# Moving two small ScalarE jobs by one and two steps in the attention loop of a transformer layer

**Trace summary.** One profiled execution on the slowest core, in us unless ns is written; L12 is line 12 of the kernel. 1 busy time (PEld: TensorE's weight loads), 2 busy tenths in 40 slices (PEclk: granted clock), 3 DMA queues, 4 the chain that ended last, 5 costly groups with the idle time before them and its releaser, 6 DMA issues.

```text
span 211.0 us, 7951 instructions; the slowest of 8 cores (207.3 to 211.0 us)
## 1 busy us (share of the span) xinstructions
PE 183.4 (87%) x3379; PEld 129.1 (61%) x3379; DVE 147.6 (70%) x386; ACT 149.6 (71%) x254; POOL 106.4 (50%) x118
## 2 busy tenths in 40 slices
PE   0088789797998999499999999999989899999994
PEld 0055432332545766377776776766666689999994
DVE  0694358997888999479899898944234367777673
ACT  2155599999896999657777865878878846555561
POOL 8940046559999960799999989750000012400000
PEclk9999999999996999979999999999999999999999
DMA  5900361904453678383669869454433000000000
GB/s 113 254 22 2 74 82 39 129 2 99 126 124 78 154 159 233 84 218 88 181 140 192 222 160 299 130 128 112 115 108 103 0 5 3 2 3 12 5 0 12
DMA packets 15571, 21.15 MB, mean 100 GB/s; under 512 B 3312, under 2 KB 9712, under 8 KB 15088
## 3 DMA queue, kind: packets, MB, share of 16 engines
q1 hardware_dynamic: 14240, 15.99, 32.9%
q0 software_dynamic: 1152, 4.19, 7.0%
q10 hardware_dynamic: 144, 0.47, 1.2%
HBM read 14.69 MB, written 4.39 MB: 90 GB/s over the span
## 4 chain that ended last, share of the span: by engine, by line
PE 62%; DVE 17%; ACT 10%; issue 6%; ACTq 0%; DVEq 0%
PE psO L1466 12%; DVE mx L982 11%; PE psS L1380 8%; PE psM L1549 7%; PE psS L1420 6%; PE psS L1535 6%; PE psM L1332 4%; PE psS L1316 3%; PE psM L1285 2%; ACT ex L698 2%; PE psS L1303 2%; PE psO L1535 2%; PE psM L1535 1%; PE psS L1356 1%; ACT xn L793 1%
## 5 line engine op out<-in xcount | busy, mean ns | idle before, releaser
L793 ACT ACTIVATE xn<-psS 128x1024 f32<-128x1024 f32 x64 | 65.4, 1023 | 21.5 <-PE psS L1380 20.8
L982 DVE TENSOR_REDUCE mx<-psM 128x1 f32<-128x512 f32 x90 | 57.4, 683 | 8.5 <-PE psM L1332 7.5
L1332 PE MATMUL psM<-kst,qb 64*128 64x512 f16 x112 | 42.3, 396 | 3.3 <-DVE mx L969 1.9
L1466 PE MATMUL psO<-xn,V 128*17 128x128 f32 x1024 | 41.3, 280 | 0.1
L1420 PE MATMUL psS<-qb,kst 64*128 64x128 f16 x512 | 37.1, 221 | 0.0
L1380 PE MATMUL psS<-acur,pst 48*128 48x64 f16 x768 | 31.5, 194 | 3.7 <-issue 3.2
L1380 PEld LDWEIGHTS psS<-acur,pst 48*128 48x128 f16 x768 | 21.3, 96 | 14.1 <-issue 11.7
L1466 PEld LDWEIGHTS psO<-xn,V 128*17 128x17 f32 x1024 | 22.7, 97 | 7.9 <-issue 1.9
L1420 PEld LDWEIGHTS psS<-qb,kst 64*128 64x128 f16 x512 | 25.1, 97 | 0.1
L846 ACT ACTIVATE G<-psS,b1s 128x128 f32<-128x128 f32 x43 | 15.5, 368 | 10.0 <-PE psS L1535 5.3
L1549 PE MATMUL psM<-pst,hid 128*128 128x128 f32 x128 | 21.1, 289 | 0.7 <-DVE xs L1187 0.4
(11 more groups left out here) (210 smaller groups left out, 322.3 us busy)
## 6 DMA issues: line engine op xcount, KB each, us to landing
p_parts<-pp SPq DMA_DIRECT2D x7, 512.0 KB, 4.6
pst<-p_parts SPq DMA_DIRECT2D x12, 256.0 KB, 4.2
xs<-w POOLq DMA_DIRECT2D x4, 512.0 KB, 5.7
xT<-w POOLq DMA_DIRECT2D x4, 512.0 KB, 6.2
pst<-w SPq DMA_DIRECT2D x4, 512.0 KB, 4.5
kst<-pst SPq DMA_DIRECT2D x12, 128.0 KB, 4.4
pst<-p_parts SPq DMA_DIRECT2D x12, 128.0 KB, 3.4
xs<-x SPq DMA_DIRECT2D x4, 256.0 KB, 7.4
```

The lines of the kernel that those rows point to most:

```text
L793: nc.scalar.activation(ET[:, k % 2, :], psS[:, k % 2, :], ACT.Exp).then_inc(s["exps"], 1)
L982: nc.vector.reduce_max(mx[:, job.m:job.m + 1], max_banks[job.bank], AX_X).then_inc(s["mxused"], 1)
L1332: nc.tensor.matmul(out, qb[side, n, gr].rearrange("p z i -> p (z i)"), kst[side, gr, cols(c)], start=True, stop=True).then_inc(s["mxs"], 1)
L1466: ins = nc.tensor.matmul(psO[32 * r:32 * r + VW, a * P:(a + 1) * P], V[:, j, at, :], ET[:, k % 2, at * P:(at + 1) * P], start=j == 0 and a ...
```

**Old kernel.**

| What | Value |
|---|---|
| Time, median of 2 runs | 217.09 us (216.24 to 217.95) |
| Profiled execution, its own time | 212.82 us |
| Span of its slowest core | 211.0 us |
| TensorE matmul busy | 183.4 us (87%) |
| VectorE busy | 147.6 us (70%) |
| ScalarE busy | 149.6 us (71%) |
| Chain that ended last | PE 62%, DVE 17%, ACT 10%, issue 6% |
| Granted TensorE clock, median of each die | 0.999 and 0.988 |

**Reference program.**

```python
attn_scores = jnp.einsum('bihd,bjhd->bhij', q, k) / scale
relation_probs = jax.nn.softmax(logits, axis=-1)
bias = jnp.einsum('bijk,hk->bhij', relation_probs, logical_bias)
attn_scores = attn_scores + gate * bias
attn_weights = jax.nn.softmax(attn_scores, axis=-1)
out = jnp.einsum('bhij,bjhd->bihd', attn_weights, v).reshape(b, s, d)
return out @ Wo.T + bo
...
x = x + _L0_attn_ref(_layernorm(x, axis=-1), ...)
x = x + _L0_ffn_ref(_layernorm(x, axis=-1), ...)
```

**Change tried.** ScalarE copies a unit's outputs behind the second exponential of the next unit, and writes the top columns two steps behind the shift rows.

```diff
                 for k in range(STEPS):
                     n, j = divmod(k, T)
                     exps(k)
-                    if n > 0 and j == 0:
+                    if n > 0 and j == 1:
                         copy_outputs(n - 1)
                     if n > 0 and j == OUT_TRANSPOSE_AT - 1:
                         copy_transposed(n - 1)
                     if j == SHIFT_AT and n + 1 < UNITS:
                         shift_rows(n + 1)
-                        if n + 2 < UNITS:
-                            top_columns(n + 2)
+                    if j == SHIFT_AT + 2 and n + 2 < UNITS:
+                        top_columns(n + 2)
                     if k in beside:
                         step, *which = beside[k]
                         step(*which)
```

**Outcome.** New time over old: 1.0131, so slower.

| What | Before | After |
|---|---|---|
| Median | 217.63 us (10 executions) | 218.88 us (11 executions) |
| Ratio, 95% interval | | 1.0131 [1.0077, 1.0185] |
| Profiled execution, its own time | 212.82 us | 217.57 us |
| Span of its slowest core | 211.0 us | 215.8 us |

The kernel became 1.3% slower, 2.8 us of 217. The ratio leaves out executions in a slower state (one die over 1% longer at a lower clock, or the whole over 1.5% above the kernel's fastest execution), which the medians of the table include, so it differs from the ratio of the medians.

The account below looks back on a forecast made before the run. TensorE was taken to bound the attention loop, about 1.4 us per key step. 217.1 + 2.7 (three copy waits) - 0.2 (top columns), with a little absorbed by VectorE's backlog, gave 219.4 us, range 217.3 to 221.3.

Parts of the forecast that it names:

- main step: Attention loop, first product with V of a new unit: waits for the later output copy, 3 x 0.9 = +2.7 us.
- two small ones: Stalls a little absorbed by VectorE's backlog of maxima; top columns' new place gains 0.1 to 0.3 us in all.
- The copy had 0.28 us of slack: Output copy ended 96.20, product with V began 96.48; behind the second exponential, 0.9 us of TensorE idle in three units.
- Nothing behind the wait gives it back: TensorE after each delayed product with V: goes on at its full pace, so the 0.9 us stays lost.
- VectorE's backlog of row maxima: VectorE during TensorE's new stalls: its backlog of maxima absorbs a little of them, within the 219.4 us forecast.
- Moving the top columns: ScalarE, 0.45 us of writes two steps later: gains 0.1 to 0.3 us in all; first unit's place idle in either order.
- The strongest way to a clearly slower kernel: Each TensorE stall drops its clock: three 5.3 us slices at 0.7, some 4.8 us more, 224 us; over 2% slower: 9 in 100.

**Why the prediction was right.**

The prediction was 219.4 us, 2.3 us or 1.1% above a kernel that takes 217.1; measured was 1.3% more, 2.8 us, with an interval of 0.8 to 1.9%. Its main step was right, and two small ones missed.

The main cause is the copy. ScalarE takes its work in order, and the copy of a finished unit's outputs now stands behind an exponential of 1.02 us whose input is complete only when that unit's last product with V is already done. TensorE's next product with V overwrites the bank being copied and must wait. After the change all eight cores show three such waits, 2.7 us in all in the slowest of them; before, none. With the copy moved alone the kernel took 1.0146 [1.0071, 1.0221] times as long as before, and with the top columns of `shpad` moved alone 1.0049 [0.9997, 1.0101] times.

- The copy had 0.28 us of slack, and behind the exponential it would make TensorE idle for 0.9 us in each of three units. Right: the three waits were 0.91, 0.82 and 0.96 us. The sum was scores complete, plus one exponential, plus the copy, less the moment when TensorE is out of other work. With half of the exponential put behind the copy the waits fell to 1.4 us in all: they go with the length of what stands before the copy. The mean of the cores' spans then stood 1.2 us above before (standard error of the difference 0.4), against 2.4 for the whole change, whose executions are of another time, and 3.1 with the copy moved alone. The Trainium skill, PSUM — Partial Sum Buffer, section "Engine vs sequencer instructions", states that ScalarE's queue is strictly first in, first out and that matmuls start and complete in program order. The trace agrees: both engines kept their program order around the wait.
- Nothing behind the wait gives it back. Right. The step with the wait grew from 1.71 to 2.70 us, and TensorE's next step took 1.34 us as before.
- A little, 0.2 us in the sum, would be absorbed by VectorE's backlog of row maxima. This missed. VectorE idled 0.97 us during the wait, and the same 0.23 us as before stood ahead of its next reductions. The sum without this term is +2.5 us; the +2.8 measured, between 1.7 and 4.0 by its interval, can't tell the two sums apart.
- Moving the top columns, ScalarE's 0.45 us of writes into `shpad` behind the shift rows, would gain 0.1 to 0.3 us in all, and nothing in the first unit, where their place was taken to be idle on ScalarE in either order. This step missed. It was read from one core, in which TensorE happened to stand still for 2.8 us at that very place. In cores where it didn't, the top columns had pushed the exponentials behind them there too: with them moved alone, the shortest stretch from the shift rows to the output copy fell by 0.48 us in the first unit and by 0.18 us in the second. That local gain of some 0.66 us does not show in the time, 1.0049 [0.9997, 1.0101] of before, nor in the median of the eight cores in the first unit (6.46 us before, 6.58 after), where five cores took longer than the shortest three. Where it went was not found; it is smaller than the scatter from execution to execution.
- The strongest way to a clearly slower kernel would be a granted clock that falls behind each wait. It did not come. In the slowest core the clock was 1.00 in the stretches around all three new waits (93.5 to 98, 120 to 125 and 147.5 to 152.5 us). Six of the eight cores stood at half, the 1.2 GHz level, for some microseconds between 84 and 102 us, but each of them had fallen before its first new wait, and from 102 to 170 us all eight stood at 1.00 through the second and third. The mean clock of the cores over the executions that the ratios compare is 0.992 for the changed kernel and 0.992 for the kernel before.

A warning on the two profiles. Their own times differ by 4.8 us, 2 us more than the kernels do. The execution profiled before was a lucky one: 212.82 us, where the lowest of all others of that kernel is 214.08. Part of the difference is TensorE's idle time marked "issue", which no event in the profile explains. Between 84 and 170 us it averages about 2.5 us per core in that execution, and 3.2 to 3.6 us in one execution each of the changed kernel and of the three kernels made from it (the copy moved alone, the top columns moved alone, the exponential cut in two). That is no effect that the change can be charged with on this evidence; a reader who subtracts two spans would book it as one.

**What to carry to other kernels.**

When a job on one engine releases a buffer for the bottleneck engine, put it in the queue where its input becomes ready, and ahead of anything that the bottleneck needs later. Work out the slack both ways: scores ready + 1.02 us exponential + 0.37 us copy, against the moment when TensorE runs out of other work. If something must stand ahead of it, cut that something shorter: here half an exponential in place of a whole one took the three waits from 2.7 to 1.4 us. And read a step's idle time in several cores before calling a place free: one core may be waiting there for a reason of its own.

**What the runs showed of the hardware.**

Cutting an exponential in two is cheap on ScalarE: 0.60 and 0.62 us for two pieces of 512 columns, against 1.02 us whole, so 0.20 us more in busy time. With the copy between the pieces the three together ran 1.37 us (90.08 to 91.45), where the whole exponential and the copy behind it ran 1.29 us (94.64 to 95.93). From 1.02 and 0.60 us the columns cost about 0.82 ns each and the rest 0.18 us, as an estimate. The Trainium skill, ScalarE: Activation LUTs, section "Rules for kernel authors", budgets about 0.83 ns per element, and about 0.3 us per instruction whose bias comes through a pointer operand. The trace agrees with the first figure; the second is not tested by these exponentials, which are given no bias.

Only 256 of the 512 columns of the bank psO are in use, and it is tempting to alternate between its halves so that the product needn't wait for the copy. This was not tried. The Trainium skill, PSUM — Partial Sum Buffer, section "PSUM bank collisions raise a hardware error", states that two engines must not access one bank within the same 32 partitions at the same time, whatever columns they touch. No run here shows it.
